# Projections of q, k and v as three float16 passes behind the second maxima, in an adaLN transformer block

## What was changed

The projections use float16. The weights are multiplied by 64 and split into a high and a low part (ScalarE, VectorE, once, from PSUM); each tile's h is split by a ScalarE copy (`high_h`) and a GpSimd subtraction (`low_h`). Products are high x high, high x low weights, low h x high weights. Bias, rotary tables and v carry the factor 64 or its inverse. The whole q, k projection now stands in shot 1; the statistics of the next tile move in front of the rotary products; `low_h` stands in front of the row modulation on GpSimd. Two pairs of semaphores are merged.

```diff
+        w16 = sb("w16", [P, KC, 2, 3 * D], F16)
+        h16 = sb("h16", [P, 2, KC, P], F16)
@@ GpSimd
+            def low_h(T):
+                pool.wait_ge(h_high, T + 1)
+                nc.gpsimd.tensor_tensor(h16[:, 1, :, :], h_t[:, :, :], h16[:, 0, :, :], ALU.subtract).then_inc(h_low, 1)
             rstd_of(0)
             rstd_of(1)
+            low_h(0)
...
             for T in range(LEAD):
                 rotate(T)
+                low_h(T + 1)
                 if T + 2 <= LEAD:
                     rstd_of(T + 2)
...
                 if U >= QT + 1:
                     row_power(U - QT - 1)
                     row_hat(U - QT - 1)
+                if T + 1 < NT:
+                    low_h(T + 1)
+                if U >= QT + 1:
                     row_modulate(U - QT - 1)
@@ TensorE
+            def project_qk(T, part, ps, kept_before):
+                if part == 0:
+                    pe.wait_ge(h_high, T + 1)
                     ge(pe, qt_kept, kept_before)
                     mm(ps, ones3[:, :], bias3[:, 0:2 * D], start=True, stop=False)
-                last = mm(ps, h_t[:, k, :], w_qkv[:, k, 0:2 * D], start=False, stop=(k == KC - 1))
+                    for k in range(KC):
+                        for piece in range(2):
+                            mm(ps, h16[:, 0, k, :], w16[:, k, piece, 0:2 * D], start=False, stop=False)
+                else:
+                    pe.wait_ge(h_low, T + 1)
+                    for k in range(KC):
+                        last = mm(ps, h16[:, 1, k, :], w16[:, k, 0, 0:2 * D], start=False, stop=(k == KC - 1))
                     last.then_inc(qk_ps, 1)
...
-                    if s < KC and T < NT:
-                        project_qk(T, s, ps_b[:, :], T)
+                    if s == 1 and T < NT:
+                        for part in range(2):
+                            project_qk(T, part, ps_b[:, :], T)
@@ ScalarE
+            def high_h(T):
+                act.wait_ge(ht_done, KC * T + KC)
+                nc.scalar.activation(h16[:, 0, :, :], h_t[:, :, :], ACT.Copy).then_inc(h_high, 1)
...
                 if T:
                     keep_kt(T - 1, lead_banks(T - 1)[1])
+                if T + 1 < LEAD:
+                    high_h(T + 1)
                 hi_parts(T)
...
                     exps(U, s)
+                    if s == 0 and U and T < NT:
+                        high_h(T)
@@ VectorE
             modulate(0, ps_pv)
+            for n, ps in enumerate((ps_sc[:, 0, :], ps_sc[:, 1, :], ps_max[:, 0, :])):
+                dve.wait_ge(wt_kept, n + 1)
+                nc.vector.scalar_tensor_tensor(out=w16[:, :, 1, n * D:(n + 1) * D], in0=ps.rearrange("p (i o) -> p i o", i=KC),
+                                               scalar=W_SCALE, in1=w16[:, :, 0, n * D:(n + 1) * D],
+                                               op0=ALU.mult, op1=ALU.subtract).then_inc(wt_low, 1)
...
+                    if s == 1 and T + 1 < NT:
+                        statistics(T + 1)
                     if s == 1 and T < NT:
                         rope(T, ps_b[:, :])
-                    if s == 2 and T + 1 < NT:
-                        statistics(T + 1)
```

More of the change, by code:

```diff
@@ L166, in attention_part @@
         wo_gated = sb("wo_gated", [P, 2, KC, D])
-        w_qkv = sb("w_qkv", [P, KC, 3 * D])
+        w16 = sb("w16", [P, KC, 2, 3 * D], F16)
+        h16 = sb("h16", [P, 2, KC, P], F16)
         w_o = sb("w_o", [P, KC, D])
@@ L230, in attention_part @@
         sw_loaded, sw_cleared = sem("sw_loaded"), sem("sw_cleared")
-        row_stats, row_mv_done, row_var, row_rs = sem("row_stats"), sem("row_mv_done"), sem("row_var"), sem("row_rs")
+        row_stats, row_var, row_rs = sem("row_stats"), sem("row_var"), sem("row_rs")
         hat_done, scaled_done, h_done = sem("hat_done"), sem("scaled_done"), sem("h_done")
@@ L246, in attention_part @@
         mods_ps, bias_split, setup_chain = sem("mods_ps"), sem("bias_split"), sem("setup_chain")
+        wt_low, h_high, h_low = sem("wt_low"), sem("h_high"), sem("h_low")
         stats_done, rstd_done, xhat_done = sem("stats_done"), sem("rstd_done"), sem("xhat_done")
-        mv_done, var_done = sem("mv_done"), sem("var_done")
+        var_done = sem("var_done")
         xt_ps, ht_done, qk_ps, v_ps = sem("xt_ps"), sem("ht_done"), sem("qk_ps"), sem("v_ps")
@@ L402, in _ @@
             nc.gpsimd.memset(sw[:, :, :], 0.0).then_inc(sw_cleared, 1)
-            nc.gpsimd.memset(ones3[:, :], 1.0).then_inc(consts_done, 1)
+            nc.gpsimd.memset(ones3[:, :], W_SCALE).then_inc(consts_done, 1)
             nc.gpsimd.memset(neg_half[:, :], -0.5).then_inc(consts_done, 1)
@@ L597, in x_transposes @@
                 last.then_inc(xt_ps, 1)
-            def project_qk(T, k, ps, kept_before):
-                if k == 0:
-                    pe.wait_ge(ht_done, KC * T + KC)
+            def project_qk(T, part, ps, kept_before):
+                if part == 0:
+                    pe.wait_ge(h_high, T + 1)
                     ge(pe, qt_kept, kept_before)
                     mm(ps, ones3[:, :], bias3[:, 0:2 * D], start=True, stop=False)
-                last = mm(ps, h_t[:, k, :], w_qkv[:, k, 0:2 * D], start=False, stop=(k == KC - 1))
-                if k == KC - 1:
+                    for k in range(KC):
[5 more added lines that the diff above has]
+                        last = mm(ps, h16[:, 1, k, :], w16[:, k, 0, 0:2 * D], start=False, stop=(k == KC - 1))
                     last.then_inc(qk_ps, 1)
@@ L612, in project_v @@
                 for k in range(KC):
-                    last = mm(ps[:, 0:D], h_t[:, k, :], w_qkv[:, k, 2 * D:3 * D], start=(k == 0), stop=(k == KC - 1))
+                    for part, piece in ((0, 0), (0, 1), (1, 0)):
+                        last = mm(ps[:, 0:D], h16[:, part, k, :], w16[:, k, piece, 2 * D:3 * D],
+                                  start=(k == 0 and part == 0 and piece == 0), stop=(k == KC - 1 and part == 1))
                 last.then_inc(v_ps, 1)
@@ L753, in _ @@
             pe.wait_ge(bias_spread, 48)
-            pe.wait_ge(wt_kept, 3)
+            pe.wait_ge(wt_low, 3)
             for T in range(LEAD):
                 ps_q, ps_v = lead_banks(T)
-                for k in range(KC):
-                    project_qk(T, k, ps_q, T - 1)
+                for part in range(2):
+                    project_qk(T, part, ps_q, T - 1)
                 project_v(T, ps_v, T - 1)
@@ L869, in _ @@
                 act.wait_ge(wt_ps, n + 1)
-                nc.scalar.activation(w_qkv[:, :, n * D:(n + 1) * D], ps.rearrange("p (i o) -> p i o", i=KC),
-                                     ACT.Copy).then_inc(wt_kept, 1)
+                nc.scalar.activation(w16[:, :, 0, n * D:(n + 1) * D], ps.rearrange("p (i o) -> p i o", i=KC),
+                                     ACT.Copy, scale=W_SCALE).then_inc(wt_kept, 1)
+            def high_h(T):
+                act.wait_ge(ht_done, KC * T + KC)
+                nc.scalar.activation(h16[:, 0, :, :], h_t[:, :, :], ACT.Copy).then_inc(h_high, 1)
+            act.wait_ge(rope_loaded, 32)
+            for table in (cos_t, sin_t):
+                nc.scalar.activation(table[:, :, :], table[:, :, :], ACT.Copy, scale=1.0 / W_SCALE).then_inc(rope_loaded, 1)
+            high_h(0)
             def keep_v(T, ps, after_unit=None):
@@ L879, in keep_v @@
                 nc.scalar.activation(v_sb[:, par, t, :, 0:DK], ps[:, 0:D].rearrange("p (h d) -> p h d", h=H),
-                                     ACT.Copy).then_inc(v_kept, 1)
+                                     ACT.Copy, scale=1.0 / W_SCALE).then_inc(v_kept, 1)
             def hi_parts(T):
@@ L948, in _ @@
                     keep_kt(T - 1, lead_banks(T - 1)[1])
+                if T + 1 < LEAD:
+                    high_h(T + 1)
                 hi_parts(T)
             keep_kt(LEAD - 1, ps_a[:, :])
+            high_h(LEAD)
             keep_shift(0)
@@ L1063, in statistics @@
                 nc.vector.bn_stats(bn[:, :], xs[:, par, t, :]).then_inc(stats_done, 1)
-                dve.wait_ge(stats_done, T + 1)
-                nc.vector.bn_aggr(mean_var[:, :], bn[:, :]).then_inc(mv_done, 1)
-                dve.wait_ge(mv_done, T + 1)
+                dve.wait_ge(stats_done, 2 * T + 1)
+                nc.vector.bn_aggr(mean_var[:, :], bn[:, :]).then_inc(stats_done, 1)
+                dve.wait_ge(stats_done, 2 * T + 2)
                 nc.vector.tensor_scalar(var_eps[:, :], mean_var[:, 1:2], LN_EPS, None, ALU.add).then_inc(var_done, 1)
@@ L1148, in row_statistics @@
                 nc.vector.bn_stats(row_bn[:, :], rows[:, par, t, D:2 * D]).then_inc(row_stats, 1)
-                dve.wait_ge(row_stats, Y + 1)
+                dve.wait_ge(row_stats, 2 * Y + 1)
                 ge(dve, hat_done, Y - 1)
-                nc.vector.bn_aggr(row_mv[:, at, :], row_bn[:, :]).then_inc(row_mv_done, 1)
-                dve.wait_ge(row_mv_done, Y + 1)
+                nc.vector.bn_aggr(row_mv[:, at, :], row_bn[:, :]).then_inc(row_stats, 1)
```

(5 more changed lines are left out.)

## What the kernel has to compute

```python
# x: (8, 512, 256), 16 heads of 16, rotary positions, causal softmax; 8 experts of width 1024, one per token
mod = (silu(c) @ wmod).reshape(8, 6, 1, 256)
sa, ca, ga, sb, cb, gb = (mod[:, n] for n in range(6))         # ga, gb are then kept off zero
h = layernorm(x) * (1 + ca) + sa
Q, K, V = h @ Wq.T + bq, h @ Wk.T + bk, h @ Wv.T + bv          # the projections that change
Q, K = rope(Q), rope(K)
x = x + ga * (softmax(causal(Q @ K.T / 4)) @ V @ Wo.T + bo)
h = layernorm(x) * (1 + cb) + sb
x = x + gb * top1_expert_ffn(h)
```

## Where the time went without the edit

| | |
|---|---|
| median of 3 runs | 790.11 us (788.54 to 791.86) |
| profiled execution | 788.82 us, span 787.0 us |
| busy over the span | PE 698.1 us (89%), DVE 597.4 (76%), ACT 506.4 (64%), POOL 455.0 (58%) |
| busy from 200 to 320 us, in the units | PE 114.25 us, DVE 103.98, ACT 100.24, POOL 91.99 |
| granted TensorE clock | 0.967 over the span, 1.00 from 200 to 320 us |

### One profiled run, no edit

One profiled execution on the slowest core, in us unless ns is written; L12 is line 12 of the kernel. 1 busy time (PEld: TensorE's weight loads), 2 busy tenths in 40 slices (PEclk: granted clock), 3 DMA queues, 4 the chain that ended last, 5 costly groups with the idle time before them and its releaser, 6 DMA issues. The chain is left out here.

```text
span 787.0 us, 20856 instructions
## 1 busy us (share of the span) xinstructions
PE 698.1 (89%) x7310; PEld 433.4 (55%) x7310; DVE 597.4 (76%) x1238; ACT 506.4 (64%) x1001; POOL 455.0 (58%) x577
## 2 busy tenths in 40 slices
PE   6858889999999999999999888755999999999993
PEld 4533434455455544554554443434788878788772
DVE  5767787988988978879889767348577777777774
ACT  1426788888888888888888878733444444444441
POOL 4313454777777777777777868851254444445331
PEclk8998999999999999999999999966999999999998
DMA  8104233244344443534633537539666642232100
GB/s 266 41 1 102 89 92 110 69 128 132 115 149 122 137 133 110 148 121 95 152 104 113 154 101 163 133 109 384 223 205 213 212 139 78 82 89 85 35 20 0
DMA packets 61362, 97.48 MB, mean 124 GB/s; under 512 B 8404, under 2 KB 42317, under 8 KB 60752
## 3 DMA queue, kind: packets, MB, share of 16 engines
q1 hardware_dynamic: 56272, 79.36, 34.0%
q0 software_dynamic: 4992, 16.79, 6.8%
HBM read 69.47 MB, written 34.51 MB: 132 GB/s over the span
## 5 line engine op out<-in xcount | busy, mean ns | idle before, releaser
L1116 DVE TENSOR_REDUCE row_max<-ps_max 128x2 f32<-128x768 f32 (+2 forms) x192 | 199.6, 1040 | 51.2 <-PE ps_max L653 51.1
L926 ACT ACTIVATE prob<-ps_sc 128x1024 f32<-128x1024 f32 (+1 forms) x192 | 169.2, 882 | 60.4 <-PE ps_sc L680 59.4
L1464 PE MATMUL ps_h<-tok_t,w_all 128*128 128x128 f16 x1872 | 156.4, 219 | 0.6 <-DVE tok_t L1639 0.3
L1464 PEld LDWEIGHTS ps_h<-tok_t,w_all 128*128 x1872 | 130.8, 98 | 41.8 <-issue 2.1
L1534 ACT ACTIVATE hid<-ps_h,b_t 128x128 f32<-128x128 f32 x312 | 89.3, 368 | 95.3 <-PE ps_h L1464 95.3
L434 POOL TENSOR_SCALAR_AFFINE_SELECT prob<-prob 128x512 f32<-128x512 f32 x128 | 82.5, 645 | 86.5 <-ACT prob L926 86.1
L1381 POOL DMA_INDIRECT slot_mem<-row_dram,token x39 | 55.7, 1428 | 120.3 <-DVE y L1674 99.8
L1477 PE MATMUL ps_y<-w_all,hid_parts 128*128 x312 | 118.0, 379 | 1.3 <-DVE hid_parts L1649 1.3
L693 PE MATMUL ps_pv<-prob,v_sb 128*32 128x512 f32 (+3 forms) x1024 | 88.8, 442 | 0.3 <-POOL prob L434 0.2
L646 PE MATMUL ps_max<-k_t,q_t 64*128 64x512 f16 (+3 forms) x512 | 68.6, 304 | 22.8 <-DVE row_max L1116 22.1
L1479 PE MATMUL ps_y<-w_all,hid_parts 128*128 x312 | 85.1, 273 | 0.0
(11 more groups left out here) (257 smaller groups left out, 1322.3 us busy)
## 6 DMA issues: line engine op xcount, KB each, us to landing
raw<-w SPq DMA_DIRECT2D x64, 256.0 KB, 3.0
w_dram<-halves SPq DMA_DIRECT2D x64, 256.0 KB, 3.3
w_all<-w_dram SPq DMA_DIRECT2D x20, 512.0 KB, 4.6
row_dram<-rows SPq DMA_DIRECT2D x32, 256.0 KB, 3.4
w_all<-w_dram SPq DMA_DIRECT2D x3, 2048.0 KB, 13.0
mod_rows<-mods_dram SPq DMA_DIRECT2D x16, 256.0 KB, 7.2
row_dram<-mods_dram SPq DMA_DIRECT2D x32, 128.0 KB, 4.4
xs<-x SPq DMA_DIRECT2D x24, 128.0 KB, 3.3
```

The source lines that it names most:

```text
L926: nc.scalar.activation(p_kb[:, :, first * L:(first + n) * L], ps_sc[:, :, 0:n * L], ACT.Exp, scale=SCALE).then_inc(exp_done, 1)
L1116: nc.vector.tensor_reduce(dst, ps_max[:, :, 0:n * L].rearrange("p j (m l) -> p j m l", m=n), AX.X, ALU.max).then_inc(max_done, 1)
L1464: last = mm(o, w[:, :, k, f, :][:, bass.ds(e, 1), :].rearrange("p e m -> p (e m)"), tok_t[:, j % 2, piece, k, :], start=(n == 0 and f % HF ...
```

## Expected

The prediction took VectorE's waits for TensorE at the start of 27 units as the bound. 790 us - 19 us in units + 6 us in the lead made 777 us, said as 775 us for the shorter projection; range 764 to 790 us.

## Measured

The kernel now needs 0.83% less time.

The changed kernel takes 783.99 us (781.76 to 786.52, 5 runs) against 790.11 us (788.54 to 793.71, 5 runs); the ratio is 0.9917, with a 95% interval from 0.9888 to 0.9947. The profiled execution took 782.81 us, with a span of 781.0 us.

The account below looks back on a forecast made before the run.

Parts of the forecast that it names:

- 19 us won in 27 units: Units that also project a later tile: each keeps 0.7 us from the earlier second maxima and rotary products, 19 us gained.
- 6 us lost in the lead: Five lead tiles before the units: 1 us lost a tile and 1 us for the weights' low parts, 6 us.
- 2 us for the shorter projection: q, k projection on TensorE: it shrinks too, so the total was said as 775 us instead of 777 us.
- the reason given for the gain, the new order: Start of a unit: bias and first projection half, about 1.2 us, leave the front of the second scores; statistics fill VectorE's wait.
- a saving from 2.26 to at most 1.83 us: Units' q, k projection on TensorE: six float16 passes cost at most 1.83 us against 2 x 1.13 us before.
- the part of the 1.1 us that would be lost: Rest of each unit: only 0.7 us kept, as ScalarE gets a 0.38 us copy and GpSimd a 0.73 us subtraction.
- The rival forecast of 808 us: VectorE-ScalarE-GpSimd-TensorE chain late in each unit, 0.5 us lost a unit, 6 us in lead; slower by over 0.5%: 0.13.
- The chain that the forecast argued with: Lead: high half behind ScalarE's 1.02 us copy of k, low half and next rstd behind that; 1 us a tile.

Follow-up runs that it names:

- filler in the lead: Changed kernel plus 20 unread 128-column TensorE products before each projection of tiles 1 to 4; 782.13 us against 791.76 us, ratio 0.9858.

## Looking back

### Why the gain was less than half of the forecast

The forecast was 775 us, with 764 to 790 us as the range: 19 us won in 27 units, 6 us lost in the lead, and 2 us for the shorter projection. Measured were 784 us: the direction and the range held, but the kernel gained 6.1 us where 15 were forecast. In the profiled executions the 27 units gained 12.4 us where 21 were forecast, the lead lost 4.0 us where 6 were, and 2.4 us were lost behind these units, for which the sum had nothing. That the direction held is in part luck: the reason given for the gain, the new order, was worth 0.1 us in 26 units.

A "plain" unit is below one in which no batch's router logits are computed. VectorE's rotary products take the finished projection of q and k, and the weighing products are TensorE's, of the probabilities with v.

- **What bounds the unit: the wrong wait.** The forecast took VectorE's 1.24 us wait for TensorE, in front of the second row maxima of a unit, for the limit, and moved the bias and the first half of the projection out of that wait. It said that the second maxima would start 1.1 us earlier, and that was right: 1.07 us. The step that failed is the next one, that the rotary products come 0.9 us earlier: they came 0.41 us earlier in a plain unit and 0.33 us in one with router logits, and a unit was shorter by 0.5 us on average and not by 0.7. They wait for TensorE's queue, which works through the same products in either order, from the weighing products to the end of the projection; moving the projection moved VectorE's wait from the maxima to the rotary products. The unit whose rows the forecast used is one with router logits, too: there VectorE waited 0.88 us in front of the rotary products, in a plain unit 0.31 us. With the order alone changed and float32 kept, the kernel took 793.73 us against 791.76 us (ratio 1.0019, 0.9996 to 1.0042), and 26 units took 371.05 us against 371.13 us.
- **The main cause of the gain** is the float16 passes: for q and k six of them keep TensorE 1.30 us where the two float32 products (four records), in the same order, kept it 1.82 us, and that 0.52 us is the whole difference between a plain unit with the new order in float32 (14.10 us) and one of the changed kernel (13.58 us). It all lies ahead of the rotary products; behind them both take 7.97 us, so v's float16 passes have no share in it that shows. Over 26 units the gain was 13.5 us, of which the order alone gave 0.1. The forecast had this as a saving from 2.26 to at most 1.83 us and counted only 2 us for it on top.
- **What the order itself gives and costs.** It opens a gap of 0.23 us in which TensorE waits for the first maxima. With the bias product put back into that gap, the kernel took 775.44 us (the changed kernel 783.99), and 26 units another 7.0 us less, almost all of it in units without router logits. So the bias was better left in front of the second maxima.
- **The statistics of the next tile (VectorE's mean and variance) were taken for work that fills a wait, and they do, but they had filled one before.** Between the third and the fourth maxima VectorE now waits 0.55 us for TensorE; the two start 1.76 us apart where they had been 1.87 us apart, a gain of 0.1 us and not of the statistics' 0.75 us.
- **ScalarE's copy and GpSimd's subtraction**, which split h into its two halves, were made responsible for the part of the 1.1 us that would be lost. In plain units they were not the limit: with the third pass's products left out and both kept, the unit fell to 13.25 us, and in the changed kernel's trace TensorE is never idle in front of that pass from 80 to 440 us. In units with router logits the same omission brought the rotary products 0.42 us earlier, but the unit became only 0.06 us shorter (14.39 us); TensorE then waits 0.33 us for ScalarE's copy of the logits, and whether the new copy of h delays that one was not tested. The rival forecast of 808 us (27 x 0.5 us and 6 us on 790 make 809.5), in which their chain arrives late in every unit, did not come about.
- **The lead** was to lose 6 us, 1 us for each of five tiles and 1 us for the weights' low parts; VectorE's first negation of row maxima, at which the units begin, came 4.0 us later. The first tile's rotary products came only 0.2 us later, so the low parts cost little. The chain that the forecast argued with accounts for 1.2 to 1.3 us over the next four tiles, read from the executions with the bias put back and with the third pass left out, in which TensorE kept its clock up to 42 us; the rest went mostly with a clock of 0.57 from 29 to 37 us in the profiled execution, where the kernel before had 1.00.
- **The granted clock was not in the sum.** In 13 later executions of the kernel before, a mean clock of 0.954 went with 794.3 us (two executions) and 0.967 with 788.4 to 789.4 us (four): about 0.4 us for each 0.001. These executions average 0.960, the five of the changed kernel 0.953, which by that slope is an estimated 2.8 us. At 0.956 four executions of the kernel before average 793.6 us and the one of the changed kernel took 782.8 us, 10.8 us less; that is one execution, and a rough figure. In the profiled executions the clock was 0.50 from 64 to 72 us in the changed kernel and from 60 to 66 us before, in the first unit, which took 1.1 us longer; why the clock stayed low for longer wasn't found. That the float16 passes themselves lower the clock isn't shown: with the order alone the ten executions also lie at 0.954 to 0.961.

### What to carry to other kernels

A wait at the head of a chain is no gain to be collected until the next instruction on the same engine has been followed too: if it waits for the same producer, an earlier start only moves the wait. Add up the producer's own queue between the two fixed points; here only what shortened that queue, or filled a gap in it, shortened the loop, and only until another engine's queue took over. And look where an engine waits for a moment after a reordering: a small product that depends on nothing belongs there.

### What the runs showed of the hardware

The same instructions were granted different clocks in different executions. In unit 27, the first that projects nothing and so has the same instructions in all these kernels, TensorE waits 1.52 us for ScalarE's copy of the logits in the kernel before and in the changed one alike; the clock then held in one and fell in the other. Before, from 448 us (busy time and count of PE, PEld, DVE, ACT, POOL, then the granted clock, the DMA share and GB/s):

```profile
448.00:452.00 4.00, 2.53 (x46) 1.20 (x42) 2.33 (x5) 3.51 (x6) 3.64 (x6) 1.00 0.53 175
452.00:456.00 4.00, 2.95 (x33) 1.52 (x33) 1.80 (x2) 3.03 (x8) 1.86 (x3) 1.00 0.13 40
```

The changed kernel, from 440 us:

```profile
440.00:444.00 4.00, 2.47 (x43) 1.24 (x41) 1.95 (x3) 3.52 (x5) 3.66 (x5) 1.00 0.55 167
444.00:448.00 4.00, 3.19 (x29) 1.68 (x32) 1.50 (x2) 2.43 (x5) 1.44 (x3) 0.73 0.08 30
```

From its negation to the next this unit took 13.88 us with the full clock and 15.06 us without; it also stayed at 13.89 us in the changed kernel with the bias put back in front, and took 15.98 to 16.05 us with the order alone changed, with the third pass left out, and with filler in the lead. Why the clock fell in some and not in others stays open. The Trainium skill says of a kernel's start, in "TensorE: Matmul & The Clock Gate", section What's actually happening, that the number of slow products differs between runs of one kernel; the rows above, 440 us and more into the execution, show that here it isn't confined to the start, and the mean clock of the kernel before lay between 0.954 and 0.967 in 13 executions.

Some of VectorE's instructions also changed length, from 200 to 440 us, though the instructions themselves are the same. Groups by line, before:

```profile
L1103 DVE TENSOR_TENSOR k_aug<-rot,k_aug 128x256 f16<-128x256 f32 x17 | 12.7, 750 | 0.0
...
L1072 DVE TENSOR_SCALAR xhat<-xs,mean_var,rstd 128x256 f32<-128x256 f32 x17 | 8.2, 484 | 0.0
```

The changed kernel:

```profile
L1106 DVE TENSOR_SCALAR xhat<-xs,mean_var,rstd 128x256 f32<-128x256 f32 x17 | 12.5, 734 | 0.0
...
L1137 DVE TENSOR_TENSOR k_aug<-rot,k_aug 128x256 f16<-128x256 f32 x18 | 7.5, 418 | 0.0
```

The normalisation went from 484 to 734 ns, the low part of k from 750 to 418 ns, the two together from 1234 to 1152 ns. Which other engine's work each of them now meets was not isolated.
